# Attention and quantised feed-forward block: where the clip, the quantiser's scale and the output's scale are made

## What was changed

Each row of `gn` gets four more columns, the first of which is set once to the clip constant; the largest magnitude is taken over 1,025 numbers, so that it comes out clipped. The clip-and-scale instruction on VectorE (L740) is gone. VectorE inverts the maximum, ScalarE multiplies the inverse by 127 into the quantiser's scale, and GpSimd multiplies the maximum by a constant made once (the mean magnitude of the second weight over 127) into the output's scale, which ScalarE made before. GpSimd does this multiplication and the quantising ahead of the power, still after the second normalising pass. The first and last steps outside the loop grow: the loop begins at step 8 in place of 4.

```diff
--- before.py
+++ after.py
@@ -95,6 +95,7 @@
         w1_t = sb("w1_t", [P, C, F], BF16)
         w2_t = sb("w2_t", [P, FC, D], BF16)
         w_mean = sb("w_mean", [P, 2])
+        w_out = sb("w_out", [P, 1])
         bias_mov = sb("bias_mov", [P, F], BF16)
         g1_bc = sb("g1_bc", [P, D])
         b1n_bc = sb("b1n_bc", [P, D])
@@ -128,6 +129,7 @@
         mag_done = sem("mag_done")
         mag_sum = sem("mag_sum")
         mean_done = sem("mean_done")
+        w_out_done = sem("w_out_done")
         w_rounded = sem("w_rounded")
         w_clamped = sem("w_clamped")
         tern_done = sem("tern_done")
@@ -219,8 +221,8 @@
         g_ssq = sb("g_ssq", [P, 2, T])
         g_ve = sb("g_ve", [P, 2, T])
         g_r = sb("g_r", [P, 2, T])
-        g_max = sb("g_max", [P, 2, T])
-        g_cl = sb("g_cl", [P, 4, T])
+        g_max = sb("g_max", [P, 4, T])
+        g_inv = sb("g_inv", [P, 2, T])
         g_qs = sb("g_qs", [P, 2, T])
         g_dq = sb("g_dq", [P, 4, T])
         h_inv = sb("h_inv", [P, NB, T])
@@ -246,7 +248,8 @@
         g_centred = sem("g_centred")
         g_affine = sem("g_affine")
         g_maxed = sem("g_maxed")
-        g_clipped = sem("g_clipped")
+        floor_set = sem("floor_set")
+        g_inverted = sem("g_inverted")
         gqs_done = sem("gqs_done")
         gdq_done = sem("gdq_done")
         gq_done = sem("gq_done")
@@ -277,7 +280,7 @@
         b2n_bc = sb("b2n_bc", [P, F], scope=ffn_mem)
         bias_st = sb("bias_st", [P, 2, P], BF16, scope=ffn_mem)
         g = sb("g", [P, 2, T, F], scope=ffn_mem)
-        gn_low = sb("gn_low", [P, 2, T, F], scope=ffn_mem)
+        gn_low = sb("gn_low", [P, 2, T, F + 4], scope=ffn_mem)
         late_mem = ExitStack()
         probs = sb("probs", [KV, 2, HC, C, ROWS], scope=late_mem)
         q_t = sb("q_t", [P, 2, C, ROWS], scope=late_mem)
@@ -290,9 +293,12 @@
         late_pad = sb("late_pad", [P, 1024], scope=ffn_mem)
         g_dev = sb("g_dev", [P, T, F], BF16, scope=ffn_mem)
 
-        gn_high = sb("gn_high", [P, 2, T, F], scope=ffn_mem)
-        gn = [gn_low[:, 0, :, :], gn_low[:, 1, :, :], gn_high[:, 0, :, :], gn_high[:, 1, :, :]]
-        gn_half = [a.bitcast(F16) for a in gn]
+        gn_high = sb("gn_high", [P, 2, T, F + 4], scope=ffn_mem)
+        gn_rows = [gn_low[:, 0, :, :], gn_low[:, 1, :, :], gn_high[:, 0, :, :], gn_high[:, 1, :, :]]
+        gn = [a[:, :, 0:F] for a in gn_rows]
+        gn_floor = [a[:, :, F:F + 1] for a in gn_rows]
+        gn_floored = [a[:, :, 0:F + 1] for a in gn_rows]
+        gn_half = [a.bitcast(F16) for a in gn_rows]
         gt_p = banks[:, 0:T, :].bitcast(F16).rearrange("p t (f n) -> p t f n", n=P)
         gt_words = banks[:, 0:T, :]
         g_t_words = g_t[:, :, :, :].rearrange("p t f n -> p t (f n)").bitcast(F32)
@@ -301,7 +307,7 @@
         u_p = [pair_a.rearrange("p a n -> p (a n)"), pair_b.rearrange("p a n -> p (a n)")]
 
         A0, L0, L1 = -5, 24, NB - 5
-        FFN_L0, FFN_L1, FFN_END = 4, NB - 3, NB + 3
+        FFN_L0, FFN_L1, FFN_END = 8, NB - 3, NB + 3
         N_CONST = 6 + C * T
         SPLIT = (0, (NB - 12) // 2, NB - 12, NB)
         W_STEP = 4
@@ -496,19 +502,23 @@
                 def ffn(j, n):
                     p, q = n % 2, 1 - n % 2
                     r3 = (n + 3) % 4
-                    b = j + 1
-                    if live(b, NB):
-                        pool.wait_ge(gve_done, b + 1)
-                        after(pool, gqs_done, j)
-                        after(pool, g_affine, j * T + T)
-                        pool.tensor_tensor(g_r[:, q, :], g_ve[:, q, :], neg_half[:, 0:T], ALU.pow).then_inc(gr_done, 1)
                     b = j - 1
                     if live(b, NB):
-                        if isinstance(j, int):
-                            pool.wait_ge(gqs_done, b + 1)
+                        if live(j, NB):
+                            pool.wait_ge(g_affine, j * T + T)
+                        pool.wait_ge(gqs_done, b + 1)
+                        if isinstance(j, int) and j == 1:
+                            pool.wait_ge(w_out_done, 1)
+                        pool.tensor_tensor(g_dq[:, r3, :], g_max[:, r3, :], w_out[:, 0:1].to_broadcast([P, T]),
+                                           ALU.mult).then_inc(gdq_done, 1)
                         for t in range(T):
                             pool.tensor_scalar(gn[r3][:, t, :], gn[r3][:, t, :], g_qs[:, q, t:t + 1], MAGIC_H,
                                                ALU.mult, ALU.add).then_inc(gq_done, 1)
+                    b = j + 1
+                    if live(b, NB):
+                        after(pool, g_affine, j * T)
+                        pool.wait_ge(gve_done, b + 1)
+                        pool.tensor_tensor(g_r[:, q, :], g_ve[:, q, :], neg_half[:, 0:T], ALU.pow).then_inc(gr_done, 1)
                     b, r = j - 4, n
                     if live(b, NB):
                         pool.wait_ge(out_done, b * T + T)
@@ -537,7 +547,7 @@
                 for r in range(4):
                     pool.wait_ge(x1_stored[r], NB * 4)
                 ffn(3, 3)
-                steps(pool, FFN_L0, FFN_END + 1, FFN_L0, FFN_L1, ffn, 4)
+                steps(pool, 4, FFN_END + 1, FFN_L0, FFN_L1, ffn, 4)
                 for r in range(4):
                     pool.wait_ge(stored[r], NB * 4)
 
@@ -576,6 +586,7 @@
                     dve.tensor_scalar(w_mean[:, :], bank[2][:, 0:2], 1.0 / (F * D), CLIP, ALU.mult, ALU.max).then_inc(mean_done, 1)
                     dve.wait_ge(mean_done, 1)
                     dve.reciprocal(w_inv[:, :], w_mean[:, :]).then_inc(mean_done, 1)
+                    dve.tensor_scalar(w_out[:, :], w_mean[:, 1:2], 1.0 / QMAX, None, ALU.mult).then_inc(w_out_done, 1)
 
                 def clamp_weight(n):
                     m, part = n // 2, n % 2
@@ -722,6 +733,8 @@
                     for t in range(T):
                         dve.scalar_tensor_tensor(out=gn[n][:, t, :], in0=g[:, p, t, :], scalar=g_nm[:, p, t:t + 1],
                                                  in1=g2_bc[:, :], op0=ALU.add, op1=ALU.mult).then_inc(g_centred, 1)
+                    if isinstance(j, int) and j < 4:
+                        dve.memset(gn_floor[n], CLIP).then_inc(floor_set, 1)
 
                 def ffn(j, n, centred=False):
                     p = n % 2
@@ -732,15 +745,15 @@
                         dve.wait_ge(g_centred, j * T + t + 1)
                         dve.scalar_tensor_tensor(out=gn[n][:, t, :], in0=gn[n][:, t, :], scalar=g_r[:, p, t:t + 1],
                                                  in1=b2n_bc[:, :], op0=ALU.mult, op1=ALU.add).then_inc(g_affine, 1)
+                    if isinstance(j, int) and j < 4:
+                        dve.wait_ge(floor_set, j + 1)
+                    after(dve, gdq_done, j - 3)
                     dve.wait_ge(g_affine, j * T + T)
-                    dve.tensor_reduce(g_max[:, p, :], gn[n][:, :, :], AX.X, ALU.max,
+                    dve.tensor_reduce(g_max[:, n, :], gn_floored[n], AX.X, ALU.max,
                                       apply_absolute_value=True).then_inc(g_maxed, 1)
+                    after(dve, gqs_done, j - 1)
                     dve.wait_ge(g_maxed, j + 1)
-                    after(dve, gdq_done, j - 3)
-                    dve.tensor_scalar(g_cl[:, n, :], g_max[:, p, :], CLIP, 1.0 / QMAX, ALU.max, ALU.mult).then_inc(g_clipped, 1)
-                    dve.wait_ge(g_clipped, j + 1)
-                    after(dve, gq_done, (j - 1) * T)
-                    dve.reciprocal(g_qs[:, p, :], g_cl[:, n, :]).then_inc(gqs_done, 1)
+                    dve.reciprocal(g_inv[:, p, :], g_max[:, n, :]).then_inc(g_inverted, 1)
 
                 def add_y(b, r):
                     dve.wait_ge(xr_done, b + 1)
@@ -838,7 +851,7 @@
                 ffn(3, 3)
                 invert_scales(2)
                 split_last()
-                steps(dve, FFN_L0, NB, FFN_L0, FFN_L1, ffn, 4)
+                steps(dve, 4, NB, FFN_L0, FFN_L1, ffn, 4)
 
             @block.scalar
             def _(act):
@@ -942,9 +955,11 @@
                     after(act, u_ps, (b - 2) * T)
                     act.activation(bias_st[:, p, :], biast_p, ACT.Copy).then_inc(bt_done, 2)
 
-                def out_scale(b, r):
-                    act.wait_ge(g_clipped, b + 1)
-                    act.activation(g_dq[:, r, :], g_cl[:, r, :], ACT.Copy, scale=w_mean[:, 1:2]).then_inc(gdq_done, 1)
+                def quant_scale(b, r):
+                    p = r % 2
+                    after(act, gq_done, (b - 1) * T)
+                    act.wait_ge(g_inverted, b + 1)
+                    act.activation(g_qs[:, p, :], g_inv[:, p, :], ACT.Copy, scale=QMAX).then_inc(gqs_done, 1)
 
                 def gelus_turned(b):
                     for t in range(T):
@@ -967,9 +982,9 @@
                         for t in range(T):
                             gelu(b, t, q)
                         deviations(b, q)
-                    b = j - 2
-                    if live(b, NB):
```

(9 more changed lines are left out.)

## The program it belongs to

```python
def act_quant_fake(x):
    scale = 127.0 / jnp.clip(jnp.max(jnp.abs(x), axis=-1, keepdims=True), 1e-05)
    return jnp.clip(jnp.round(x * scale), -128.0, 127.0) / scale
def weight_quant_fake(w):
    scale = 1.0 / jnp.clip(jnp.mean(jnp.abs(w)), 1e-05)
    return jnp.clip(jnp.round(w * scale), -1.0, 1.0) / scale
def bitlinear(x, w, b):
    return jnp.einsum('btd,hd->bth', act_quant_fake(x), weight_quant_fake(w)) + b

# x: 64 sequences of 256 rows of 256 numbers; ctx: 64 x 120 x 192; 8 heads; hidden width 1024
x = x + attention(layernorm(x), ctx)
h = layernorm(layernorm(x), ln1_g, ln1_b)
h = gelu(bitlinear(h, w1, b1))                       # 256 -> 1024
h = layernorm(h, ln2_g, ln2_b)
x = x + bitlinear(h, w2, b2)                         # 1024 -> 256
```

## The kernel as it stood

| What | Value |
|---|---|
| Time, median of 3 | 1228.85 us (1228.36 to 1230.12) |
| The profiled execution: its time, its span | 1229.58 us, 1227.8 us |
| Busy over the whole span | PE 85%, VectorE (DVE) 88%, ScalarE (ACT) 68%, GpSimd (POOL) 52% |
| Busy in 960 to 1080 us, of 120 us | PE 85.85, DVE 117.18, ACT 97.48, POOL 58.86 us |
| Granted TensorE clock in that stretch | 0.96 of full speed |
| GpSimd power L504, mean of one | 733 ns |
| GpSimd copy of two numbers a row, first stage (L464), median | 187 ns |
| Chain that ended last, by engine | PE 48%, DVE 36%, issue 13% |

### Its profile

One profiled execution on the slowest core, in us unless ns is written; L12 is line 12 of the kernel. 1 busy time (PEld: TensorE's weight loads), 2 busy tenths in 40 slices (PEclk: granted clock), 3 DMA queues, 4 the chain that ended last, 5 costly groups with the idle time before them and its releaser, 6 DMA issues.

```text
span 1227.8 us, 34303 instructions
## 1 busy us (share of the span) xinstructions
PE 1037.7 (85%) x12174; PEld 738.3 (60%) x12208; DVE 1077.9 (88%) x1638; ACT 837.9 (68%) x2152; POOL 635.6 (52%) x863
## 2 busy tenths in 40 slices
PE   6999999999999999999998577776777777777765
PEld 4777777777777777777775244444444444444443
DVE  2588998988888888888888999999999999999995
ACT  3556665666566666666546668888887788887792
POOL 3255555655555555555554554454455445544555
PEclk8999999999999999999999879999999999999997
DMA  5566766766777765657653102222222222222225
GB/s 140 141 147 147 167 144 159 128 135 137 147 149 163 147 144 144 146 147 150 144 124 92 27 13 35 34 27 33 34 34 26 34 34 32 27 34 34 28 32 60
DMA packets 144447, 114.25 MB, mean 93 GB/s; under 512 B 51548, under 2 KB 134876, under 8 KB 144376
## 3 DMA queue, kind: packets, MB, share of 16 engines
q1 hardware_dynamic: 126248, 95.85, 35.2%
q0 software_dynamic: 17408, 16.78, 11.6%
q10 hardware_dynamic: 720, 0.66, 0.2%
HBM read 71.23 MB, written 33.63 MB: 85 GB/s over the span
## 4 chain that ended last, share of the span: by engine, by line
PE 48%; DVE 36%; issue 13%; POOL 1%; DMA 1%; ACT 1%; DVEq 0%; another core or an unknown queue 0%; ACTq 0%; POOLq 0%
DVE g_max L736 12%; PE banks L1206 8%; PE banks L1193 8%; DVE gn_high L733 7%; DVE gn_low L733 7%; PE banks L1125 6%; PE banks L1170 5%; PE banks L1136 5%; PE banks L1145 4%; DVE g_cl L740 4%; PE banks L1156 3%; PE banks L1158 2%; PE banks L1184 2%; PE banks L1159 1%; DVE gn_high L723 1%
## 5 line engine op out<-in xcount | busy, mean ns | idle before, releaser
L880 ACT ACTIVATE probs<-banks 120x512 f32<-120x512 f32 x256 | 132.2, 602 | 86.0 <-PE banks L1175 85.9
L504 POOL TENSOR_TENSOR g_r<-g_ve,neg_half 128x2 f32<-128x2 f32 x64 | 46.9, 733 | 253.9 <-DVE gn_low L733 131.1
L635 DVE TENSOR_REDUCE nm_part<-banks 128x16 f16<-128x1920 f32 x64 | 138.1, 2158 | 36.7 <-PE banks L1125 36.5
L1113 PE MATMUL banks<-w_t,g_t 128*128 128x256 bf16 x1024 | 125.5, 277 | 43.1 <-ACT g_t L953 43.0
L491 POOL TENSOR_TENSOR f_r<-f_ve,neg_half 128x2 f32<-128x2 f32 x62 | 43.8, 706 | 205.1 <-DVE f_ve L680 203.4
L928 ACT ACTIVATE g<-banks,h_dq 128x1024 f32<-128x1024 f32 x128 | 142.0, 1124 | 10.4 <-PE banks L1077 9.2
L923 ACT ACTIVATE g_dev<-g,g_sum 128x1024 bf16<-128x1024 f32 x128 | 148.4, 1160 | 0.0
L1113 PEld LDWEIGHTS banks<-w_t,g_t 128*128 128x128 f16 x1024 | 97.0, 99 | 72.0 <-issue 41.4
L1071 PE MATMUL banks<-w_t,h_t 128*128 128x512 bf16 x478 | 130.2, 413 | 5.5 <-issue 2.8
L1206 PE MATMUL banks<-wo_sb,o_t 128*128 128x256 f32 x512 | 127.4, 393 | 5.6 <-DVE o_t L768 5.6
L1193 PE MATMUL banks<-xt,wq_c 128*128 128x256 f32 x512 | 126.8, 391 | 0.0
(11 more groups left out here) (146 smaller groups left out, 2710.8 us busy)
## 6 DMA issues: line engine op xcount, KB each, us to landing
x_in<-in_x SPq DMA_DIRECT2D x64, 256.0 KB, 4.4
xt<-in_x_t SPq DMA_DIRECT2D x64, 256.0 KB, 3.7
xr<-in_x SPq DMA_DIRECT2D x64, 256.0 KB, 6.0
out<-xr SPq DMA_DIRECT2D x64, 256.0 KB, 6.8
out<-res POOLq DMA_DIRECT2D x64, 256.0 KB, 4.5
r_bc<-r_rows SPq DMA_DIRECT2D x64, 128.0 KB, 4.6
ctx_t<-in_ctx_t SPq DMA_DIRECT2D x64, 120.0 KB, 3.3
w_raw<-in_w_t SPq DMA_DIRECT2D x8, 256.0 KB, 4.3
```

The source lines that it names most:

```text
L635: dve.tensor_reduce(nm_part[:, q, :, 0:T * C], s_p, AX.X, ALU.max, negate=True).then_inc(max_done, 1)
L880: act.activation(probs[:, p, j, :, :], sc_p[:, j, :, :], ACT.Exp, scale=SCALE).then_inc(probs_done, 1)
L1113: pe.matmul(y2_p[:, t, :], g_t[:, t, f, :], w2_t[:, f, :], start=(t == 0 and f == 0), stop=False, skip_group_check=True)
```

## Forecast, written ahead of the run

VectorE was taken to bound the steady loop. 34 us from 58 steps and some 2 us from the ends, less 0.5 us behind the last block, were summed to -36 us: 1193 us, with 1185 to 1206 us for 8 in 10.

## On the chip

Run time went down by 2.9%.

The changed kernel takes 1192.5 us (median of 4 runs, 1190.66 to 1195.43) against 1228.61 us (1226.73 to 1230.12) for the kernel before on the same chip: a ratio of 0.971 with a 95% interval of 0.968 to 0.974, or 36.1 us less. The profiled execution took 1190.66 us with a span of 1188.9 us.

What follows compares the result with a forecast made beforehand.

Steps and rivals of the forecast that it cites:

- the pace-setter: Steady loop: VectorE sets the pace, busy 117 of 120 us; ScalarE stands idle for 2.38 us every second step.
- the whole gain as the clip's: VectorE, each loop step: the clip, as if held until GpSimd has quantised, takes 0.69 us, which the change removes.
- The allowance for contention: Loop steps: 0.1 us a step lost to GpSimd's work beside VectorE's, with the power falling on the centring pass.
- The saving predicted for a step: VectorE, each loop step: the clip's 0.69 us less 0.10 us allowed for contention.
- 34 us from 58 steps: Steady loop: 58 steps, each saving 0.69 us less 0.10 us, give 34 us.
- 2 us more from the few other steps and the last centring: Two steps at either end, and the last block's centring no longer beside GpSimd: some 2 us more saved.
- 0.5 us of loss behind the last block: End of the kernel: the longer chain of the last block takes 0.5 us back.
- The rival that didn't come: Every step: quantising slides onto the centring pass, costing 0.86 us against 0.69 saved, or 1239 us; slower given 0.05.

## Afterwards

### Why the prediction was right

**What bounds the stage.** The prediction took VectorE as the pace-setter, with ScalarE having room. That held: in 120 us of the loop VectorE is busy 115 us in the changed kernel, ScalarE 105 us, GpSimd 65 us, and the step went with VectorE's chain. ScalarE has come closer. Once in every four steps the trace shows VectorE idle for 0.41 us ahead of the centring pass, and puts it down to ScalarE's negative mean:

```profile
951.70 0.20 ACT L951 ACTIVATE g_ve<-g_ssq 128x2 f32<-128x2 f32 x1
...
958.65 0.71 POOL L521 TENSOR_TENSOR g_r<-g_ve,neg_half 128x2 f32<-128x2 f32 x1
...
959.26 2.48 DVE L734 SCALAR_TENSOR_TENSOR gn_low<-g,g_nm,g_bc 128x1024 f32<-128x1024 f32 x2 [0.41 <-ACT g_nm L947]
```

That reading does not hold. The mean that ended just before, at 958.97, belongs to the next block: the power at 958.65 is for the block that is centred at 959.26, it uses that block's variance (951.70), and ScalarE makes a block's mean ahead of its variance. So its own mean had been ready since before 951.9, some 7 us. With GpSimd's old order put back the same gap is 0.41 us too and is put down to nothing that the trace shows; the kernel before has 0.30 to 0.32 us there. It comes once in each pass of the loop, ahead of its first block. What fills it the trace doesn't show.

**The main cause.** The kernel became 36 us faster because VectorE no longer waits, between maximum and centring pass, for GpSimd to finish quantising. The clip on two numbers a row took 0.69 us in the kernel before, and it ended 0.02 us after the quantising (1007.31 and 1007.29 us in one step). The last clip of the kernel before, with GpSimd idle, took 0.17 us:

```profile
1213.57 0.17 DVE L740 TENSOR_SCALAR g_cl<-g_max 128x2 f32<-128x2 f32 x1
```

With the clip put back into the changed kernel, where the quantising ends with the maximum, it took 0.24 us and the kernel 1213.8 us. With GpSimd's old order put back as well it took 0.85 us and the kernel 1247.6 us. So the clip was held, as the prediction read it, and some 0.17 us was its own.

**Two cures for one wait.** The change takes the held instruction away and also moves the work that held it. Put back alone, the clip costs 21.3 us and GpSimd's old order (power ahead of quantising) 19.8 us; together they cost 55.1 us, more than the 41.1 us of the sum, since the long hold needs both. (The changed kernel and the experiments were timed apart, with 1228.61 and 1230.64 us for the kernel before, so such differences are good to some 2 us; between the first and the last maximum the profiles give 19.1, 17.2 and 56.3 us.) The prediction counted the whole gain as the clip's, 0.69 us a step, and looked at the new order only for what it might cost. For this kernel the sum came out, but taking the clip away in the old order leaves 0.26 us a step on VectorE: the centring pair then takes 2.85 us in place of 2.48, beside the last 0.6 us of quantising. What else the change did (the scales moved to ScalarE and GpSimd, longer rows, a later loop start) gave nothing back: with clip and old order both in place the kernel took 1247.6 us against 1230.6 us for the kernel before, 17 us more, because the product ahead of the quantising makes the hold longer (0.85 us against 0.69) and the two gaps told of next were there.

**The allowance for contention was given to the wrong thing.** The prediction allowed 0.1 us a step for the power beside the centring pass. That cost nothing: the centring pass takes 1282 ns in both kernels. Instead, two gaps ahead of the maximum and the inverse grew, from about 0.03 to 0.10 us each. In the kernel before, the maximum had one wait and the inverse the wait on VectorE's own instruction first; the change put a wait on another engine's work ahead of VectorE's own in both places. Writing the two waits ahead of each in the other order took a step from 7.66 to 7.53 us and the kernel to 1185.1 us. The saving predicted for a step was 0.59 us; measured, 8.23 - 7.66 = 0.57 us: the clip and a gap beside it (0.72) less the two gaps (0.14). The net is as forecast, the term that fills it is another.

**The ends.** Predicted were 34 us from 58 steps, 2 us more from the few other steps and the last centring, and 0.5 us of loss behind the last block. Measured between maxima, 58 steps gave 33.9 us, the first four 2.0 us (48.5 to 46.6 us), and the last 2.4 us (9.85 to 7.47 us), as its centring and second pass take 2.48 and 2.47 us where they took 3.34 and 3.33 us. So the ends gave 4.3 us and not 2. Behind the last maximum 2.3 us were lost (16.55 to 18.8 us) and not 0.5. Both terms were too small by about 2 us and cancel, which is luck. The block before the last is now quantised only after the last second pass, and its product down stands ahead of the last block's transposes (3.57 us until 1177.9, transposes at 1178.1). Both ran at the lower level of TensorE's clock: from 1158 to 1166 us, with TensorE busy 5.06 of 8 us, the granted clock was 0.79 on average, and from there to 1179 us it was 0.50. The granted clock of four stretches at the end of the changed kernel is the last figure but two:

```profile
1158.00:1166.00 8.00, 5.06 (x37) 3.27 (x34) 7.79 (x7) 2.58 (x9) 4.75 (x7) 0.79 0.31 35
1166.00:1174.00 8.00, 6.07 (x33) 3.88 (x33) 6.44 (x6) 2.45 (x7) 4.77 (x7) 0.50 0.28 34
1174.00:1179.00 5.00, 4.69 (x26) 3.44 (x27) 0.00 (x0) 1.30 (x4) 4.40 (x4) 0.50 0.71 81
1179.00:1185.00 6.00, 3.03 (x27) 2.33 (x25) 0.00 (x0) 2.22 (x5) 2.42 (x2) 0.94 0.88 110
```

At 0.50 (1.2 GHz) 16 products took 3.57 us, at the higher level (2.4 GHz) 1.91 us. But the kernel before had a stretch at the lower level behind its last maximum too, in which its last such products took 3.46 us:

```profile
1216.77 3.46 PE L1113 MATMUL banks<-w_t,g_t 128*128 128x256 bf16 x16
```

So the lower clock by itself is no difference between the two, and the order is what changed; how much of the 2.3 us each makes was not separated.

**The sum.** Between the first and the last maximum the profiled executions differ by 38.2 us, ahead of the first by 2.9 us, behind the last by -2.3 us; 38.2 - 2.3 = 35.9 us are the change's. Ahead of the first maximum lies mostly the attention stage, which the change doesn't touch: kernels that share it, the experiments, reached that maximum at 673.4 to 677.5 us, so the 2.9 us are not the change's. The medians differ by 36.1 us, against 36 us in the forecast.

**The rival that didn't come.** The forecast named a way to 1239 us: the quantising slides onto the centring pass in every step. The quantising ends with the maximum in the changed kernel, because the product ahead of it took 0.19 us and ScalarE's scale was there in time. Where it was made to slide, by the old order, it cost 0.26 us a step and 1212.3 us.

### What to carry to other kernels

A tiny VectorE instruction that shows several times the duration of its fellows may be a wait in disguise: compare its end with the end of the GpSimd instruction beside it, and its duration with one that has GpSimd idle (0.69 against 0.17 us here). It can be cured by removing it, perhaps by another operation that isn't held (the inverse wasn't; the swap itself was not tried), or by having GpSimd finish sooner; price these together, as they overlap. On the engine that sets the pace, gaps of 0.07 us count too: where an instruction waits on two semaphores, try the order that puts the wait on the engine's own last instruction first (1192.5 to 1185.1 us here).

### What the runs showed of the hardware

Beside GpSimd's quantising (one tensor in, 1,024 numbers a row) VectorE's operations fared in three ways. The maximum (one tensor in) kept its 2.29 us and the inverse its 0.17 us. The passes with two tensors in were slowed, from 2.48 us a pair to 3.34 us in the last block of the kernel before, while the quantising went from 2.21 to 3.70 us. The clip was held until GpSimd was through. The slowing isn't spread evenly. In that last block the first instruction of the centring pair, inside which the quantising began, kept its 1.28 us, and the second, which started in the middle of it, took 2.14 us. With GpSimd's old order put back the first of the pair, started 0.6 us before the quantising ended, took 1.66 us:

```profile
1205.82 2.14 DVE L723 SCALAR_TENSOR_TENSOR gn_high<-g,g_nm,g_bc 128x1024 f32<-128x1024 f32 x1
```
```profile
964.67 1.66 DVE L734 SCALAR_TENSOR_TENSOR gn_high<-g,g_nm,g_bc 128x1024 f32<-128x1024 f32 x1
```

"VectorE: DVE Perf Modes" of the Trainium skill, in its section on the perf-mode tier table, lists a tensor with scalars in fp32 from SBUF at twice the rate and a reduction at the single rate only. "Advanced Engine Details and Errata" of the Trainium skill, section Mode Summary, says that the second Vector port is shared with GpSimd, "so GPSIMD instructions and 2p Vector instructions will interfere/block eachother". The same section's table of modes gives the one-port double rate to 16-bit numbers only, so the clip's, in fp32, is the one with both ports. By that rule the clip is blocked and the maximum is not, and the traces agree: 0.85 us for the clip, 2.29 us for the maximum. Two numbers a row were enough for it.

"GPSIMD Engine Reference" of the Trainium skill, section Key points, names Vector instructions with two SBUF inputs as the other ones that contend. The traces agree: 2.85 us for the centring pair with 0.6 us of the quantising beside it.

GpSimd's power, 0.72 us on two numbers a row, slowed no centring pass of the steady loop where it lay beside one: their mean stays at 1281 to 1282 ns. So a busy GpSimd alone doesn't slow these passes, as far as these runs show. And the order of two waits on one instruction was worth 0.07 us in three of the four steps of a pass ahead of the inverse, and as much ahead of the maximum: 7.4 us over the kernel.
